# Retention and a routed sine expert layer on one core: order of the expert stage, routing list and tail

## The diff under test

The order of the expert stage is changed on TensorE, ScalarE, VectorE and GpSimd; the output buffer is doubled (the second one lies over a routing buffer), and the token ids are copied twice, first out of the loaded rows and then to the tile that the scatters read. In attention, the routing list loses three copies on VectorE, a fourth goes to GpSimd, and statistics, rotation of q and routing are interleaved. In the tail, VectorE's operations cover a group's 512 columns, the power of minus a half becomes a logarithm and an exponential on ScalarE, and the rows in HBM are ordered by position first, then batch.

```diff
# rows in HBM
-    ... (k * TOK + b * P + s) ...
+    ... (k * TOK + s * B + b) ...
-    yg_v = yg.rearrange("(k b s) f -> s k b f", k=K, b=B)
+    yg_v = yg.rearrange("(k s b) f -> s k b f", k=K, b=B)
-        ob = sb("ob", TG * P)
+        ob = [sb("ob", TG * P)[:, :], rowbs[0][:, 0:TG * P]]
# TensorE, tiles
+                if t_in(T, 0, NTG - 1):
+                    turn_x(T + 1, 1 - par, 0)
                 if last:
                     old = table(pe, te_i, T - 1, E - 1)
                     down(T - 1, 0, old)
-                if t_in(T, 0, NTG - 1):
-                    turn_x(T + 1, 1 - par, 0)
-                if last:
                     down(T - 1, 1, old)
# ScalarE, tiles
-                wait(act, o_scattered[h], 16 * QUAD * T)
-                act.copy(ob[:, h * QUAD * P:(h + 1) * QUAD * P], P_DOWN[h])...
+                wait(act, o_scattered[par][h], 8 * QUAD * (T - par))
+                act.copy(ob[par][:, h * QUAD * P:(h + 1) * QUAD * P], P_DOWN[h])...
...
                 if first:
                     tanh(T, par, 3)
-                if last:
-                    take_outputs(T - 1, 0)
                 if t_in(T, 0, NTG - 1):
                     take_x(T + 1, 0)
...
                     for h in range(2):
                         logarithm(T, par, h)
                 if last:
-                    take_outputs(T - 1, 1)
+                    take_outputs(T - 1, 1 - par, 0)
+                    take_outputs(T - 1, 1 - par, 1)
# VectorE, tiles
                     whole_turns(T - 1, 1 - par, 0)
+                    whole_turns_off(T - 1, 1 - par, 0)
                 if first:
                     relu(T, par, 0)
                 if last:
-                    whole_turns_off(T - 1, 1 - par, 0)
+                    add_softplus(T - 1, 1 - par, 1)
                 if first:
                     relu(T, par, 1)
                 if last:
-                    add_softplus(T - 1, 1 - par, 1)
                     whole_turns(T - 1, 1 - par, 1)
# GpSimd, tiles
             def tiles(T, par):
+                if t_in(T, 0, NTG):
+                    wait_apart(pool, (xt_in[par], 64 * (T - par) + 128))
+                    pool.tensor_copy(xid[par][:, :], xt[par]...[:, :, P].bitcast(I32)).then_inc(s["idx_copied"], 1)
                 if t_in(T, 2, NTG + 2):
                     scatter_outputs(T - 2, par, 1)
                 if t_in(T, 1, NTG + 1):
+                    wait_apart(pool, (s["idx_copied"], T), *((o, 8 * QUAD * (T - 2 + par)) for o in o_scattered[1 - par]))
+                    pool.tensor_copy(oid[1 - par][:, :], xid[1 - par][:, :]).then_inc(s["ids_ready"], 1)
                     scatter_outputs(T - 1, 1 - par, 0)
-                if t_in(T, 0, NTG):
-                    wait_apart(pool, (xt_in[par], 64 * (T - par) + 128), *((o_scattered[h], 16 * QUAD * (T - 1)) for h in range(2)))
-                    pool.tensor_copy(oid[par][:, :], xt[par]...[:, :, P].bitcast(I32)).then_inc(s["idx_copied"], 1)
# routing on VectorE: ixf, slf and macc_b go, macc is kept as bfloat16
-                dve.tensor_copy(ixf[:, :]..., mi3[:, :, 0:K])...
-                dve.tensor_reduce(slf[:, :], prod[:, :]..., AX.X, ALU.add)...
-                dve.tensor_copy(macc_b[:, :], macc[:, :])...
-                dve.tensor_copy(slots[R % 2][:, :], slf[:, :])...
-                dve.tensor_copy(rowb[:, :]...[:, :, P].bitcast(I32), batch(rowid, R, GRP * K))...
+                wait(dve, s["pos_done"], R + 1)
+                    dve.tensor_reduce(slots[R % 2][:, :], prod[:, :]..., AX.X, ALU.add)...
# GpSimd, ahead of the first scatter of a group
+                    wait(pool, rows_scattered[R % 2], 16 * GRP * K * (R // 2))
+                    pool.tensor_copy(rowbs[R % 2]...[:, :, P].bitcast(I32), batch(rowid, R, GRP * K))...
# VectorE, attention body
+                    if turns:
+                        q_cos(G + 1, i // 2)
+                    if 0 <= n - 1 < B:
+                        x2_stats(n - 1, (i - 1) % GRP)
+                    if turns:
+                        q_sin(G + 1, i // 2)
+                    if i == 1 and is_in(G, 2, NG + 2):
+                        largest(G - 2)
+                    if i == 3 and is_in(G, 2, NG + 2):
+                        weigh(G - 2)
+                    if 0 <= n - 1 < B:
+                        x2_mean(n - 1, (i - 1) % GRP)
+                    if turns:
+                        q_sum(G + 1, i // 2)
# tail, ScalarE
+            act.preload_act_table_set("natural_log_exp_and_others")
...
+                    act.activation(batch(rs3, g - 1, GRP), batch(sse, g - 1, GRP), ACT.Ln)...
+                    act.activation(batch(rs3, g - 1, GRP), batch(rs3, g - 1, GRP), ACT.Exp, scale=-0.5)...
+                    wait_apart(act, (s["y_done"], g + 1))
                     for b in range(GRP):
                         n = g * GRP + b
-                        act.wait_ge(s["y_done"], n + 1)
# tail, VectorE: sse of the group before now ahead of these
-                    for b in range(GRP):
-                        dve.scalar_tensor_tensor(out=batch(o1, n), in0=batch(o2, n), scalar=ratio[...], in1=batch(o1, n), op0=ALU.mult, op1=ALU.add)
+                    dve.tensor_tensor(of_group(o2, g), of_group(o2, g), for_each(ratio, g), ALU.mult)
+                    dve.tensor_tensor(batch(o1, g, GRP * P), batch(o1, g, GRP * P), batch(o2, g, GRP * P), ALU.add)
...
-                    for b in range(GRP):
-                        dve.scalar_tensor_tensor(out=batch(o1, n), in0=batch(o1, n), scalar=rs3[...], in1=nw[:, :], op0=ALU.mult, op1=ALU.mult)
+                    dve.tensor_tensor(of_group(o1, g - 2), of_group(o1, g - 2), for_each(rs3, g - 2), ALU.mult)
+                    dve.tensor_tensor(of_group(o1, g - 2), of_group(o1, g - 2), nw[:, :].unsqueeze(1).to_broadcast([P, GRP, P]), ALU.mult)
# tail, GpSimd: the root goes
-                    root(s["rms_var"], s["rms_done"], batch(rs3, g - 1, GRP), batch(sse, g - 1, GRP), g - 1)
```

More of the change, by code:

```diff
@@ L94, in output_rows @@
     s, b, k = np.meshgrid(np.arange(P), np.arange(B), np.arange(K), indexing="ij")
-    return np.ascontiguousarray((k * TOK + b * P + s).reshape(P, B * K).astype(np.int32))
+    return np.ascontiguousarray((k * TOK + s * B + b).reshape(P, B * K).astype(np.int32))
 def wait(eng, sem, value):
@@ L168, in build @@
         mx8, mi8 = sb("mx8", GRP * 8), sb("mi8", GRP * 8, U32)
-        ixf = sb("ixf", GRP * K)
         oh = sb("oh", GRP * K * E)
         msel = sb("msel", GRP * E, BF16)
-        posb, prod, slf = sb("posb", GRP * E), sb("prod", GRP * K * E), sb("slf", GRP * K)
+        posb, prod = sb("posb", GRP * E), sb("prod", GRP * K * E)
         slots = [sb(n, GRP * K, I32) for n in ("slots0", "slots1")]
-        msum, macc = sb("msum", E), sb("macc", E)
-        macc_b = sb("macc_b", E, BF16)
+        msum, macc = sb("msum", E), sb("macc", E, BF16)
         v12 = sb("v12", B * K)
@@ L188, in build @@
         xt = [sb(f"xt{i}", TG * ROW) for i in range(2)]
+        xid = [sb(f"xid{i}", TG, I32) for i in range(2)]
         oid = [sb(f"oid{i}", TG, I32) for i in range(2)]
@@ L220, in build @@
             xln_done xln_turned xln_copied logits_done
-            lg_done max_done maxi_done ixf_done oh_done sel_done pos_done posb_done prod_done slf_done slot_done
-            row_copied row_id msum_done macc_done macc_copied v12_done
+            lg_done max_done maxi_done oh_done sel_done pos_done posb_done prod_done slot_done
+            row_copied row_id msum_done macc_copied v12_done
             cnt_done tab tab_ready scores_apart ratio_done eps_done fills_done pad_ready
             phase_ready chosen_done phase_turned phT_ready
-            idx_copied xt_turned xt_copied mf_done abs_done relu_done tanh_done ln_done sin_done
+            idx_copied ids_ready xt_turned xt_copied mf_done abs_done relu_done tanh_done ln_done sin_done
             theta_sum turns_done theta_done hid_done down_done o_copied
-            y_done sq_done rms_var rms_done yn_done out_ready out_done""".split()
+            o2_weighed y_done y_scaled sq_done rms_var rms_log rms_done yn_done out_ready out_done""".split()
         s = {n: sem(n) for n in names}
@@ L234, in build @@
         w_staged = [sem(f"w_staged{i}") for i in range(PAIRS)]
-        o_scattered = [sem(f"o_scattered{i}") for i in range(2)]
+        o_scattered = [[sem(f"o_scattered{i}{h}") for h in range(2)] for i in range(2)]
         o12_in = [sem(f"o12_in{i}") for i in range(2)]
@@ L395, in _ @@
             tiles_loop(sp, tiles)
-            for h in range(2):
-                sp.wait_ge(o_scattered[h], 16 * QUAD * NTG)
+            for i in range(2):
+                for h in range(2):
+                    sp.wait_ge(o_scattered[i][h], 16 * QUAD * NTG // 2)
             def load_outputs(g, par):
@@ L494, in positions @@
                 pe.matmul(P_POS.rearrange("p (b e) -> p b e", e=E), ones_b[:, :],
```

(109 more changed lines are left out.)

5 lines of the change are left out of this document (1 added, 4 removed).

## What the kernel has to compute

```python
x = x + retention(layernorm(x), ctx, ctx)        # x: (32, 128, 128), 16 heads of 8
h = layernorm(x)
scores = h @ router_w.T + router_bias            # 16 experts
topv, topi = top_k(scores, 2); weights = softmax(topv)
mag, freq = h @ bank_mag[e], h @ bank_freq[e]    # 128 -> 256, for the chosen experts e
hidden = tanh(mag) * cos(softplus(freq) + 0.1 + bank_phase[e])
sel = hidden @ bank_down[e]                      # 256 -> 128
out = (sel * weights).sum(over the two experts)
x = x + out * rsqrt(mean(out * out) + 1e-6) * norm_w
```

## Baseline

| | |
|---|---|
| time, median of 3 | 412.72 us (411.03 to 413.56) |
| the profiled execution's own time | 410.76 us |
| its span in the trace | 408.9 us |
| TensorE busy / share of the span | 248.1 us / 61% |
| VectorE (DVE) | 291.0 us / 71% |
| ScalarE (ACT) | 219.7 us / 54% |
| GpSimd (POOL) | 240.4 us / 59% |
| mean granted clock of TensorE | 0.819 |

### Profiler output for the unedited kernel

The page is one execution under the profiler, slowest core; times in us unless marked ns, Lnnn a source line. Parts: engine busy times, 40 slices in busy tenths (PEclk is TensorE's granted clock), DMA queues, the critical chain, the costliest instruction groups (busy, mean ns, idle before and its releaser), DMA issues. The chain is left out here.

```text
span 408.9 us, 12063 instructions
## 1 busy us (share of the span) xinstructions
PE 248.1 (61%) x4062; PEld 225.0 (55%) x4063; DVE 291.0 (71%) x776; ACT 219.7 (54%) x427; POOL 240.4 (59%) x234
## 2 busy tenths in 40 slices
PE   0396786889888873010978789789788784500000
PEld 0285675778667762000878788789788773400000
DVE  5678969899998973830258977977977888304991
ACT  1343545545464343710477987898798797203320
POOL 1651451878778768771000866766685875552891
PEclk9999969785795895555789999999999999755555
DMA  7226745665768411533777367567567450108732
GB/s 252 61 81 190 201 115 176 196 178 155 202 212 247 131 45 40 121 85 74 245 238 241 85 242 225 157 240 257 160 216 257 137 191 30 32 16 232 212 97 59
DMA packets 69729, 64.73 MB, mean 158 GB/s; under 512 B 7785, under 2 KB 53136, under 8 KB 69680
## 3 DMA queue, kind: packets, MB, share of 16 engines
q1 hardware_dynamic: 63920, 55.00, 44.8%
q0 software_dynamic: 4608, 8.54, 6.3%
q10 hardware_dynamic: 1152, 0.54, 0.7%
HBM read 31.30 MB, written 12.81 MB: 108 GB/s over the span
## 5 line engine op out<-in xcount | busy, mean ns | idle before, releaser
L1141 POOL DMA_INDIRECT expert_outputs<-ob,oid x80 | 95.2, 1190 | 71.6 <-ACT ob L699 50.3
L552 PE MATMUL ps<-xtT,wst 128*128 128x128 f32 x640 | 80.8, 284 | 15.3 <-DVE ca L988 6.6
L552 PEld LDWEIGHTS ps<-xtT,wst 128*128 128x128 f32 x640 | 76.8, 198 | 18.3 <-issue 13.5
L1111 POOL DMA_INDIRECT routed_rows<-rowb,slots x64 | 63.9, 999 | 31.0 <-issue 23.7
L595 ACT COPY turned<-ps 32x128 f32<-32x128 f32 x128 | 32.9, 257 | 55.3 <-PE ps L432 54.1
L451 PE MATMUL ps<-turned 128*128 128x128 f32 x256 | 47.3, 342 | 13.6 <-issue 12.7
L561 PE MATMUL ps<-wdn,hb 128*128 x320 | 41.7, 286 | 14.6 <-DVE hb L1025 14.6
L451 PEld LDWEIGHTS ps<-turned 128*128 128x128 f32 x256 | 41.0, 244 | 16.1 <-issue 14.1
L561 PEld LDWEIGHTS ps<-wdn,hb 128*128 128x128 f32 x320 | 38.5, 197 | 17.0 <-issue 16.8
L988 DVE SCALAR_TENSOR_TENSOR ca<-ps,phT 128x512 f32<-128x512 f32 x40 | 27.4, 685 | 25.2 <-PE ps L552 23.4
L1091 POOL TENSOR_TENSOR rstd<-ve,halfneg 128x8 f32<-128x8 f32 x11 | 19.7, 1795 | 30.9 <-DVE ve L778 22.9
(11 more groups left out here) (121 smaller groups left out, 578.4 us busy)
## 6 DMA issues: line engine op xcount, KB each, us to landing
wst<-wmf SPq DMA_DIRECT2D x80, 256.0 KB, 2.9
turned<-in_v_blocks SPq DMA_DIRECT2D x32, 256.0 KB, 3.5
xt<-routed_rows SPq DMA_DIRECT2D x80, 66.0 KB
xa<-in_x SPq DMA_DIRECT2D x8, 256.0 KB
masked<-in_ctx SPq DMA_DIRECT2D x16, 128.0 KB, 3.6
cs<-in_ctx SPq DMA_DIRECT2D x32, 64.0 KB, 4.1
masked<-expert_outputs SPq DMA_DIRECT2D x8, 256.0 KB, 3.3
ca<-expert_outputs SPq DMA_DIRECT2D x8, 256.0 KB, 4.3
```

Source lines behind the costliest of these rows:

```text
L552: mm = pe.matmul(ps[:, 2 * q + k, (2 * i + c) * P:(2 * i + c + 1) * P], wst[p][:, w:w + P], xtT[h][:, (2 * q + i) * P:(2 * q + i + 1) * P] ...
L1111: pool.indirect_dma_start(xg, bass.IndirectOffsetOnAxis(ap=slots[R % 2][:, c:c + 1], axis=0), rowbs[R % 2][:, c * ROW:(c + 1) * ROW], None ...
L1141: pool.indirect_dma_start(yg, bass.IndirectOffsetOnAxis(ap=oid[par][:, t:t + 1], axis=0), ob[:, t * P:(t + 1) * P], None, bounds_check=K * ...
```

## Forecast, written ahead of the run

The prediction took the kernel as bounded in turn by VectorE in attention, loops between engines in the expert stage, and loads and VectorE in the tail. 412.7 - 11 - 5 - 1 = 395.7, so 396 us, between 384 and 408.

## Measured

Run time went up by 1.8%.

The changed kernel is slower: 416.62 us in the median of 10 runs (413.96 to 421.74), beside 411.61 for the kernel before (405.31 to 416.69, 10 runs). The ratio is 1.0176, with a 95% interval of 1.0119 to 1.0233. The profiled execution took 416.52 us, its span is 414.5 us, the mean granted clock 0.813.

The account below looks back on a forecast made before the run.

Parts of the forecast that it names:

- 40 wider ones of about the same total: Tail: VectorE's 72 operations, 25.01 of 42 us, become 40 wider ones of similar total time; 1 us gained.
- Three engines near 12 us: Expert stage: ScalarE, TensorE and VectorE will not interleave perfectly, so a pass takes about 13.5 us; 11 us saved over ten.
- takes part of that back: Attention: VectorE loses 7.4 us of small operations over eight groups, TensorE takes back part; 5 us gained.
- The way to the other side: Whole kernel: expert loop closes again, TensorE takes attention's share, tail groups cost more; 417 us, slower by over 1% given 0.06.
- the loop through sine and hidden values: Expert stage: the loop between engines might close again through sine, hidden values and logarithms; part of the 417 us case.
- 0.5 had been put on their width: Tail: in the 417 us case, the wider operations cost 0.5 us a group more, 4 us in all.

## Afterwards

### Why the prediction was wrong

The change was predicted to bring 17 us, 11 of them in the expert stage, 5 in attention and 1 in the tail; it made the kernel 5 us slower in the median, 411.6 to 416.6 us (ratio 1.0176). The main cause of the slowdown is the tail, and within it one order: VectorE's mean of squares of a group was moved ahead of the weighing and adding of the next. With the tail's part of the change alone the old kernel takes 1.55% longer; with this one order put back in the changed kernel, and all the rest kept, it takes 410.4 us, beside 410.5 for the kernel before.

**The tail, predicted as 1 us gained.** The step that failed is "40 wider ones of about the same total": it summed operations and left out their order. That the squares of a group now wait for all its columns was said, but the wait got no price of its own. A group's squares on ScalarE can start only when VectorE has added all 512 columns, and VectorE's next work stood behind those squares. So VectorE, ScalarE and VectorE wait for one another, 4.2 us a group; from the first to the last mean of squares it is 3.94 us a group, where the old tail took 3.04. Over seven steps that is 6.3 us, less 1.1 us that the first outputs arrive earlier behind the scatters: 5.2 us, and the trace shows the tail grown by 5.0 (44.0 to 49.0 us). Part of the 4.2 us is the mean itself: beside GpSimd's adds it takes 1.05 us instead of 0.17, and the one step between means that had full scaling work but no such stretch (376.29 to 379.81) took 3.52 us. This stretch is not what the order put back takes away, since there it falls on the adding instead (1.55 us for 0.69), and the time comes back all the same. The total was mis-sized too: undisturbed, a group's four wide operations take 2.75 us on VectorE, where the two sets of four narrow ones took 2.27. With the order put back, the work from the first weighing to the end takes 1.2 us longer than in the old tail and the first outputs arrive 1.2 us sooner, so the tail takes 44.0 us again: the rest of the tail's change together is neither a loss nor a gain.

**The expert stage, predicted as 11 us gained.** The mechanism on the compute engines was right: the transposes no longer wait for the down projection, and a pass fell from 14.8 to 13.4 us, a little more than predicted. The step that failed is "Three engines near 12 us": a fourth, GpSimd, was left out. Counted as the prediction counted the other three, by the busy time from 206 to 345 us of the old kernel over 9.5 passes, it was busy 85.05 / 9.5 = 9.0 us a pass and seemed to have room. In the changed stage it is still the least busy of the four, yet its queue never waits for outputs once it runs: eight scatters and two id copies take 11.05 us of a round, the gaps, 0.30 us between most scatters and about 1 us ahead of a round's first, another 3.0, and so a round lasts 14.1 us. The change starts this queue later, 31.9 us after the stage's first table load instead of 27.8, since both output copies now stand behind the logarithms, and gives it a second copy. At the end the scatters lag 10 us behind the outputs, and the stage ends 2.3 us earlier instead of 12. With six of eight scatters in the changed kernel the lag fell to 1.6 us and the last scatter came 12.9 us earlier, of which the two scatters fewer in the last pass are 2.6; the expert part alone brought 0.65% (interval 1.36% gained to 0.06% lost).

The Trainium skill says on the page "Perfetto Trace Analysis", section "Identifying the Most-Contended Engine", that for GpSimd the occupancy is a fair measure of how close it is to its limit. Here the measurement says otherwise and decides: from 245.82 to 344.46 us GpSimd is busy 77.35 of 98.64 us, 78%, the lowest share of the four engines, and its queue was the limit. The time between its instructions is not busy time, but it belongs to the sum.

**Attention, predicted as 5 us gained.** VectorE did lose 5.1 us of work between 60 and 160 us. The step that failed is that TensorE "takes part of that back": all of it went. VectorE's wait for the scores from TensorE rose from 0.6 us to 9.6, though TensorE was busy for only 77 of these 100 us, and with the attention part alone the time stayed the same (ratio 1.0009, interval 0.9964 to 1.0054). The stage also ends with GpSimd: its last 22 routing scatters already ran back to back in the old kernel (the first starts at 157.45 us, the last at 185.12), and in the changed one they still do (158.97 to 188.08), with the row-id copy that moved there between them. From there on the stage ran at GpSimd's pace, whatever VectorE saved; this is read from the traces, and no run took that queue away.

**The way to the other side.** It was priced at 417 us, close to what came, but from other terms: the loop through sine and hidden values did not close again, the gain in attention did go, and the tail's groups grew by 0.9 us, where 0.5 had been put on their width. The width did cost about 0.5 us of VectorE a group, but it was the order that made the tail longer. That the time came near 417 us is luck.

### What to carry to other kernels

Before a loop between engines is cut, write down for every engine that serves the stage how long it needs for a round, from one start to the same start, gaps included; the next limit may be a queue with a modest busy share. When operations are made wider, look again at who waits for the whole: work that another engine must answer goes first, and the answer is collected after something independent. Work taken from a busy engine is worth only as much as the next limit leaves.

### What the runs showed of the hardware

A scatter of 128 rows takes 0.97 us on GpSimd with 0.30 us to the next while VectorE is idle, so 1.28 us; beside a busy VectorE single ones take up to 2.03 us, and the id copy of 128x8 goes from 0.2 to 1.2 us.

VectorE's mean of squares, 128x4, takes 0.15 to 0.17 us alone but 1.05 to 1.20 in the changed tail from the third group on. GpSimd's adds of the groups in that tail:

```profile
379.62 1.26 POOL L1187 TENSOR_TENSOR masked<-masked,xa  x1 [14.13 <-DVE masked L1097]
383.84 1.26 POOL L1187 TENSOR_TENSOR masked<-masked,xa  x1 [2.97 <-DVE masked L1097]
```

One add runs from 383.84 to 385.10, and the mean that starts at 384.07 ends at 385.12, with the add. In the kernel with the order put back it is the adding of two experts' outputs that grows so, from 0.69 to 1.55 us. The Trainium skill, page "SBUF — State Buffer", section "Who interferes with whom", says that a VectorE instruction with two SBUF inputs contends with a GpSimd instruction that reads SBUF, that the ports they share are held as an exclusive lock, and that the order of issue decides which of the two waits. This trace agrees, with the 1.05 us above; no run took the overlap away by itself.
